# One-hots and row picks on VectorE: comparing with a broadcast tensor in place of a scalar, in a GNN layer

## The chip, the cores and the metric

The kernel runs on one core of a Trainium2 chip. Times are device microseconds of one execution. The profile is that of one execution; the runs without a profile are given as their median.

## The reference

A graph of 12500 nodes (32 features) and 200000 edges, sorted by destination. For each edge a perceptron of four layers (64, 128, 64, 32) is applied to the destination's row and the difference of source and destination rows. The results are averaged over each node's edges, added to x, and normalised.

```
msg = jnp.concatenate([x_i, x_j - x_i], axis=-1)      # x_i = x[dst], x_j = x[src]
h = relu(msg @ W1 + b1); h = relu(h @ W2 + b2); h = relu(h @ W3 + b3)
m = h @ W4 + b4
s = segment_sum(m, dst, num_segments=12500)
x = layernorm(x + s / maximum(cnt, 1)[:, None])
```

## The kernel before

The edges are worked through in 196 steps (`S_N`) of 1024 edges (`PE2`), in two kinds. In 136 gathered steps GpSimd fetches the first-layer row of each edge's source from `z_rows` by indirect DMAs, 128 edges each, eight per step (line 585, `gather`), into a ring `xj` of ten steps; it starts twelve steps ahead. In 60 sorted steps (`is_sorted`) the step's edges have been sorted by source in the prologue, and the source rows are selected by matmuls of blocks of x with one-hots in bfloat16, 480 of them (`build_hot`, L1380; eight pieces per step, cut in three groups, `PIECES`). Sorted steps lie three or four steps apart in `STEPS`, so a usual stretch is a triple of one sorted and two gathered steps.

The destination's part of layer 1 comes from a window of 42 nodes (84 in a sorted step) by a matmul with a "pick": a one-hot of dst, 126 partitions x 1024 edges, that VectorE makes from the row of int16 numbers `dstb` (`build_pick`, L1365 and L1367; `build_wide_pick`, L1371). Layers 2 and 3 follow on TensorE, with ScalarE evacuating. Then the messages are turned so that edges are on the partitions, copied by VectorE (`copy_layer3`, L1395), and summed into the window by a matmul with the "onehot" of the destinations, 8 tiles of 128 edges by 42 or 84 nodes (`build_onehot`, L1410; `build_whole_onehot`, L1418, in the first steps). `add_sums` (L1433) adds the window to `sums`. Layer 4, the mean and the normalisation come after all steps.

Each engine has its own queue, written out by hand and run in order; they wait for each other by semaphores alone. In step s TensorE does layer 1 of s, layers 2 and 3 around it, turns the messages of s-3 and sums those of s-4, and selects parts of the sorted step to come (L964). VectorE in step s copies the messages of s-3, builds the pick of s+1 and the onehot of s-3 (used by TensorE in step s+1), builds source one-hots for sorted steps up to three ahead (`hot_of`), and adds the sums of s-4. VectorE's `pick` and `onehot` have two buffers each. GpSimd waits only for `s_turned`, that TensorE has turned the rows it would overwrite.

```
build_pick(s + 1)
onehot_free(s - 3);  build_onehot(s - 3, (0, 1))
if is_sorted(s + 1): build_wide_pick(s + 1)
build_onehot(s - 3, (2, 3));  hot_of(s, 0)
build_onehot(s - 3, (4, 5));  hot_of(s, 1)
build_onehot(s - 3, (6, 7))
add_sums(s - 4);  hot_of(s, 2)
```

Of the kernel before, what the change touches and what calls it, by code (L numbers as in the profile page):

```python
# [9 lines left out]
ALU = mybir.AluOpType  # L10
# [6 lines left out]
P = 128  # L17
# [5 lines left out]
PT = 2 * UT  # L23
PE2 = PT * T
S_N = -(-E // PE2)
WIN = 84
KN = WIN // 2
K3 = 3 * KN
# [62 lines left out]
RX = 3  # L91
# [22 lines left out]
def build(nc, x, src, dst, W1, b1, W2, b2, W3, b3, W4, b4, consts, bounds, out):  # L114
# [3 lines left out]
    with ctx:  # L118
        def sb(name, shape, dt):
            return ctx.enter_context(nc.sbuf_tensor(name, shape, dt))  # L120

        def sem(name):
            return ctx.enter_context(nc.semaphore(name))

        def part(v, first, shape):
            cols = 1
            for n in shape:
                cols *= n
            names = "abcd"[:len(shape)]
            return v[:, first:first + cols].rearrange(  # L130
                f"p ({' '.join(names)}) -> p {' '.join(names)}", **dict(zip(names, shape)))
# [12 lines left out]
        node_off = sb("node_off", [P, 3], F32)  # L144
# [25 lines left out]
        onehot = part(region, 0, (2, PT, WIN))  # L170
        pick = part(region[:, :].bitcast(BF16), 4 * PT * WIN, (2, 2, PE2))[0:K3, :, :, :]
# [19 lines left out]
        dst_rel = sb("dst_rel", [P, S_N * PT], F32)  # L191
# [37 lines left out]
        dstb = sb("dstb", [K3, RX, PE2], I16)  # L229
# [69 lines left out]
        s_pick, s_oh, s_h3c, s_acc = sem("pick_built"), sem("onehot_built"), sem("layer3_copied"), sem("sums_added")  # L299
# [14 lines left out]
        def is_sorted(s):  # L314
            return STEPS[s] < SB
# [788 lines left out]
        def _(dve):  # L1104
# [160 lines left out]
            while size <= PE2:  # L1265
                j = size // 2
# [91 lines left out]
            def build_pick(s):  # L1358
                u, v = s % RX, s % 2
                dve.wait_ge(s_dwin[u], 16 * (s // RX + 1))  # L1360
                if s >= 2:
                    for h in range(2):
                        dve.wait_ge(s_l1[h], s - 1)
                if is_sorted(s):
                    nc.vector.tensor_scalar(pick[:, v, 0, :], dstb[:, u, :], node_off[0:K3, 1:2], None, ALU.is_equal)  # L1365
                else:
                    nc.vector.tensor_scalar(pick[:, v, 0, :], dstb[:, u, :], node_off[0:K3, 0:1], None, ALU.is_equal)\  # L1367
                        .then_inc(s_pick, 1)

            def build_wide_pick(s):  # L1370
                nc.vector.tensor_scalar(pick[:, s % 2, 1, :], dstb[:, s % RX, :], node_off[0:K3, 2:3], None, ALU.is_equal)\  # L1371
                    .then_inc(s_pick, 1)

            def build_hot(b, c):
                q = b * CN + c
                dve.wait_ge(s_spread[q % QE], 16 * (q // QE + 1))
                for i, piece in enumerate(PIECES):
                    if b and c == piece[0]:
                        dve.wait_ge(s_block, len(PIECES) * (b - 1) + i + 1)
                nc.vector.tensor_scalar(hot[:, q % QN, 0:CW[c]], spread[:, q % QE, 0:CW[c]], cst[:, C_PID:C_PID + 1], None,  # L1380
                                        ALU.is_equal).then_inc(s_hot, 1)
# [21 lines left out]
                if s == 0:  # L1403
                    dve.wait_ge(s_dst_st, 2 * 16)

            def build_onehot(s, tiles):
                v, n = s % 2, STEPS[s]
                nodes, w = (iota_s, WIN) if n < SB else (iota_g, KN)
                for j in tiles:
                    last = nc.vector.tensor_scalar(onehot[:, v, j, 0:w], nodes[:, :],  # L1410
                                                   dst_rel[:, n * PT + j:n * PT + j + 1], None, ALU.is_equal)
                if j == PT - 1:
                    last.then_inc(s_oh, 1)

            def build_whole_onehot(s):
                v, n = s % 2, STEPS[s]
# [25 lines left out]
            def hot_of(s, n):  # L1442
                for lead in (1, 2, 3):
                    if s >= AHEAD and s + lead < S_N and is_sorted(s + lead) and n < len(PIECES[3 - lead]):
                        build_hot(STEPS[s + lead], PIECES[3 - lead][n])
# [14 lines left out]
            def step(s):  # L1460
                if s < AHEAD + 3:
                    early_step(s)
                    return
                if s < S_N and is_sorted(s):
                    copy_x(s)
                if s <= S_N + 2:
                    copy_layer3(s - 3)
                if s + 1 < S_N:
                    build_pick(s + 1)
                if s <= S_N + 2:  # L1470
                    onehot_free(s - 3)
                    build_onehot(s - 3, (0, 1))
                if s + 1 < S_N and is_sorted(s + 1):
                    build_wide_pick(s + 1)
                if s <= S_N + 2:
                    build_onehot(s - 3, (2, 3))
                hot_of(s, 0)
                if s <= S_N + 2:
                    build_onehot(s - 3, (4, 5))
                hot_of(s, 1)  # L1480
                if s <= S_N + 2:
                    build_onehot(s - 3, (6, 7))
                add_sums(s - 4)
                hot_of(s, 2)

            build_pick(0)
            for s in range(AHEAD):
# [66 lines left out]
            for n in range(len(CHUNKS) + LAG + 1):  # L1554
                if n > LAG:
                    variance(n - LAG - 1)
                if n < len(CHUNKS):
                    c0, w = CHUNKS[n]
# [44 lines left out]
```

## Time and profile before

| | |
|---|---|
| median of three runs | 1553.71 us (1542.68 to 1553.79) |
| the profiled execution | 1556.37 us, its span 1554.5 us |
| TensorE busy (matmuls) | 1375.3 us, 88% |
| GpSimd busy | 1168.6 us, 75% |
| VectorE busy | 966.0 us, 62% |
| ScalarE busy | 605.6 us, 39% |
| TensorE's granted clock, mean | 0.937 of full speed |

The busy share is the time of the instructions that an engine runs; an engine that waits for a semaphore is idle. The rows name engines as PE (TensorE), DVE (VectorE), ACT (ScalarE), POOL (GpSimd) and SP (SyncE). Behind an arrow stands what ended an idle time. "Issue" is idle time in which an engine waited for nothing that the profile shows.

### The profile page before, as it was taken

What the parts mean: (1) busy time and instruction counts of PE and PEld (TensorE: products, weight loads), DVE (VectorE), ACT (ScalarE), POOL (GpSimd) and SP (SyncE); (2) the same over time, 40 slices, a digit from 0 to 9 for tenths busy, and PEclk for the clock granted to TensorE, in tenths of its full rate; (3) what the DMA queues carried; (4) which work ended last, traced back from release to release, by engine and by line L of the source; (5) the groups of instructions that cost most, each with busy time, mean ns of one, the idle gap of its engine ahead of it and who ended that gap; (6) DMA issues with size and microseconds to landing.
All of it is one profiled execution on the core that took longest, in us unless ns stands there. A gap on an engine that the chain in (4) does not pass through costs nothing.

```text
span 1554.5 us, 40899 instructions
## 1 busy us (share of the span) xinstructions
PE 1375.3 (88%) x14064; PEld 930.6 (60%) x14064; DVE 966.0 (62%) x3159; ACT 605.6 (39%) x952; POOL 1168.6 (75%) x1101
## 2 busy tenths in 40 slices
PE   3254999999999999999989999999899989999676
PEld 2112666666767766766756666666566656766443
DVE  5986566666666666666556666665556655666355
ACT  5354333443343443444333433434324343333323
POOL 4777777777777777777777777777777777777752
PEclk8566999999999999999999999999989998999868
DMA  7538977777767777777667777767657775775411
GB/s 183 163 88 188 296 232 228 220 223 225 226 202 233 232 225 220 224 214 228 185 176 224 209 225 215 213 201 203 196 173 233 209 217 171 233 221 158 105 30 44
DMA packets 197031, 306.55 MB, mean 197 GB/s; under 512 B 84519, under 2 KB 90010, under 8 KB 196257
## 3 DMA queue, kind: packets, MB, share of 16 engines
q1 hardware_dynamic: 161485, 267.17, 56.2%
q0 software_dynamic: 34656, 34.90, 10.5%
q8 instruction: 115, 1.88, 0.5%
q10 hardware_dynamic: 682, 1.85, 0.5%
q14 instruction: 93, 0.75, 0.2%
HBM read 289.68 MB, written 13.92 MB: 195 GB/s over the span
## 4 chain that ended last, share of the span: by engine, by line
POOL 66%; issue 20%; DVE 5%; PE 3%; DMA 3%; SPq 2%; ACT 0%; DVEq 0%; POOLq 0%; ACTq 0%
POOL xj L585 66%; DVE region L1290 1%; DVE region L1291 1%; DMA sums<-in_src 1%; SPq L524 1%; DMA x_rows<-x_p 1%; PE ps L964 1%; DMA xj<-z_rows,src_t 1%; DVE work L1156 0%; PE ps L1019 0%; PE ps L988 0%; DVE work L1162 0%; PE ps L996 0%; DMA region<-src_rows 0%; PE ps L1081 0%
## 5 line engine op out<-in xcount | busy, mean ns | idle before, releaser
L585 POOL DMA_INDIRECT xj<-z_rows,src_t x1043 | 1111.1, 1065 | 317.9 <-issue 317.0
L964 PEld LDWEIGHTS ps<-region,x_p 128*96 128x96 bf16 x6780 | 397.8, 126 | 53.8 <-issue 53.2
L964 PE MATMUL ps<-region,x_p 128*96 128x127 bf16 (+54 forms) x6780 | 418.6, 220 | 8.1 <-DVE region L1380 8.1
L731 ACT ACTIVATE work<-ps,b3s 128x512 f32<-128x512 f32 x196 | 134.7, 687 | 562.7 <-PE ps L996 554.7
L1380 DVE TENSOR_SCALAR region<-region,cst 128x1629 bf16<-128x1629 int16 x480 | 302.1, 630 | 13.3 <-DMA region<-src_rows 13.1
L1395 DVE COPY work<-ps 128x512 f32<-128x512 f32 x195 | 133.9, 687 | 271.2 <-PE ps L1004 268.9
L724 ACT ACTIVATE work<-ps,b2s 128x512 f32<-128x512 f32 x392 | 248.0, 683 | 69.8 <-PE ps L988 69.8
L716 ACT ACTIVATE work<-ps,b1s 128x512 f32<-128x512 f32 x196 | 134.7, 687 | 237.8 <-PE ps L901 237.5
L988 PE MATMUL ps<-work,w2s 64*128 64x512 f32 x784 | 224.9, 651 | 1.0 <-ACT work L716 0.9
L996 PE MATMUL ps<-work,w3s 128*64 128x512 f32 x784 | 213.3, 623 | 0.0
L1410 DVE TENSOR_SCALAR region<-iota_g,dst_rel 128x42 f32<-128x42 f32 x1056 | 206.7, 251 | 0.0
L919 PEld LDWEIGHTS ps<-cst,xj 128*128 128x128 f32 x544 | 60.2, 147 | 185.2 <-issue 185.1
L919 PE MATMUL ps<-cst,xj 128*128 128x128 f32 x544 | 93.3, 297 | 79.3 <-DMA xj<-z_rows,src_t 65.0
L988 PEld LDWEIGHTS ps<-work,w2s 64*128 64x128 f32 x784 | 59.9, 187 | 168.3 <-issue 111.9
L1019 PE MATMUL ps<-region,work 128*65 128x42 f32 x2176 | 156.2, 235 | 1.9 <-DVE sums L1433 1.9
L1019 PEld LDWEIGHTS ps<-region,work 128*65 128x65 f32 x2176 | 154.8, 145 | 3.1 <-issue 3.0
L1389 DVE CAST work<-ps 96x512 bf16<-96x512 f32 x60 | 41.2, 687 | 158.9 <-PE ps L964 153.2
L1433 DVE TENSOR_TENSOR sums<-sums,ps 65x42 f32 (+1 forms) x332 | 65.6, 198 | 108.5 <-DVE sums L1433 97.1
L1004 PE MATMUL ps<-cst,work 128*128 128x128 f32 x784 | 131.6, 292 | 0.0
L1004 PEld LDWEIGHTS ps<-cst,work 128*128 128x128 f32 x784 | 86.0, 146 | 33.9 <-issue 33.1
L1410 DVE TENSOR_SCALAR region<-iota_s,dst_rel 128x84 f32<-128x84 f32 x480 | 101.7, 268 | 0.0
L901 PE MATMUL ps<-region,ywin 126*64 126x512 bf16 x512 | 94.1, 403 | 6.4 <-DVE region L1367 6.4
(156 smaller groups left out, 810.1 us busy)
## 6 DMA issues: line engine op xcount, KB each, us to landing
dstb<-dst_rows SPq DMA_DIRECT2D x196, 252.0 KB
region<-src_rows SPq DMA_DIRECT2D x120, 391.2 KB
region<-src_rows SPq DMA_DIRECT2D x60, 407.2 KB
region<-src_rows SPq DMA_DIRECT2D x60, 403.2 KB
region<-src_rows SPq DMA_DIRECT2D x60, 376.2 KB
region<-src_rows SPq DMA_DIRECT2D x60, 375.8 KB
region<-src_rows SPq DMA_DIRECT2D x60, 374.0 KB
region<-src_rows SPq DMA_DIRECT2D x60, 366.2 KB
```

Source lines behind the costliest of these rows:

```text
L585: pool.indirect_dma_start(out=xj[:, u, j % UT, j // UT, 0:w], out_offset=None, in_=rows, in_offset=bass.IndirectOffsetOnAxis(ap=cols[:, j: ...
L716: nc.scalar.activation(h1[:, v, :], p_h1, ACT.Relu, bias=b1s[:, 0:1]).then_inc(s_r1, 1)
L724: nc.scalar.activation(h2[:, v, h, :], p_h2[:, h, :], ACT.Relu, bias=b2s[:, 0:1]).then_inc(s_r2[h], 1)
L731: nc.scalar.activation(h3[:, v, :], p_h3, ACT.Relu, bias=b3s[:, 0:1]).then_inc(s_r3, 1)
L919: turned = nc.tensor.matmul(to[:, t * T:(t + 1) * T], xj[:, u, t, :, :].rearrange("p h f -> p (h f)"), ident, start=t == 0, stop=True, is_ ...
L964: chosen = nc.tensor.matmul(ps[0:XP, XBANK[h], lo - h * UE:hi - h * UE], xb[:, a, :], hot[:, q % QN, at + lo:at + hi], start=not begun[h], ...
L988: nc.tensor.matmul(p_h2[:, h, :], w2s[r:r + H1, :], h1[r:r + H1, s % 2, :], start=True, stop=True).then_inc(s_l2[h], 1)
L996: nc.tensor.matmul(p_h3[h * H3:(h + 1) * H3, :], w3s[:, :], h2[:, s % 2, h, :], start=True, stop=True).then_inc(s_l3, 1)
L1004: turned = nc.tensor.transpose(p_ht[:, t * T:(t + 1) * T], h3[:, s % 2, t * T:(t + 1) * T], ident)
L1019: summed = nc.tensor.matmul(p_agg[:, h * KN:(h + 1) * KN], h3t[:, v, t, h, :], onehot[:, v, j, 0:KN], start=t == 0, stop=t == UT - 1)
L1380: nc.vector.tensor_scalar(hot[:, q % QN, 0:CW[c]], spread[:, q % QE, 0:CW[c]], cst[:, C_PID:C_PID + 1], None, ALU.is_equal).then_inc(s_hot, 1)
L1410: last = nc.vector.tensor_scalar(onehot[:, v, j, 0:w], nodes[:, :], dst_rel[:, n * PT + j:n * PT + j + 1], None, ALU.is_equal)
```

## The change

A pick was made by `tensor_scalar`: the row of dst numbers, compared with a scalar of each partition (`node_off`). It is now made by `tensor_tensor`, with the same column of `node_off` broadcast along the 1024 elements as second tensor. A onehot was made by eight `tensor_scalar`, one for each tile. It is now made by two `tensor_tensor` of four tiles each, with the node numbers broadcast over the tiles and `dst_rel` broadcast over the nodes. The source one-hots (L1380) stay as they are, but their places between the others change; in the step before a sorted step, which has two rounds of them in place of three, the first stands behind both halves of the onehot and the second behind the adding of sums.

```diff
-                    nc.vector.tensor_scalar(pick[:, v, 0, :], dstb[:, u, :], node_off[0:K3, 1:2], None, ALU.is_equal)
+                    nc.vector.tensor_tensor(pick[:, v, 0, :], dstb[:, u, :],
+                                            node_off[0:K3, 1:2].to_broadcast([K3, PE2]), ALU.is_equal)
                 else:
-                    nc.vector.tensor_scalar(pick[:, v, 0, :], dstb[:, u, :], node_off[0:K3, 0:1], None, ALU.is_equal)\
+                    nc.vector.tensor_tensor(pick[:, v, 0, :], dstb[:, u, :],
+                                            node_off[0:K3, 0:1].to_broadcast([K3, PE2]), ALU.is_equal)\
                         .then_inc(s_pick, 1)
 
             def build_wide_pick(s):
-                nc.vector.tensor_scalar(pick[:, s % 2, 1, :], dstb[:, s % RX, :], node_off[0:K3, 2:3], None, ALU.is_equal)\
+                nc.vector.tensor_tensor(pick[:, s % 2, 1, :], dstb[:, s % RX, :],
+                                            node_off[0:K3, 2:3].to_broadcast([K3, PE2]), ALU.is_equal)\
                     .then_inc(s_pick, 1)
...
-            def build_onehot(s, tiles):
+            def build_onehot(s, j0, j1):
                 v, n = s % 2, STEPS[s]
                 nodes, w = (iota_s, WIN) if n < SB else (iota_g, KN)
-                for j in tiles:
-                    last = nc.vector.tensor_scalar(onehot[:, v, j, 0:w], nodes[:, :],
-                                                   dst_rel[:, n * PT + j:n * PT + j + 1], None, ALU.is_equal)
-                if j == PT - 1:
-                    last.then_inc(s_oh, 1)
+                made = nc.vector.tensor_tensor(onehot[:, v, j0:j1, 0:w],
+                                               nodes[:, :].unsqueeze(1).to_broadcast([P, j1 - j0, w]),
+                                               dst_rel[:, n * PT + j0:n * PT + j1].unsqueeze(2).to_broadcast([P, j1 - j0, w]),
+                                               ALU.is_equal)
+                if j1 == PT:
+                    made.then_inc(s_oh, 1)
...
                 if s <= S_N + 2:
                     onehot_free(s - 3)
-                    build_onehot(s - 3, (0, 1))
+                    build_onehot(s - 3, 0, PT // 2)
                 if s + 1 < S_N and is_sorted(s + 1):
                     build_wide_pick(s + 1)
+                else:
+                    hot_of(s, 0)
                 if s <= S_N + 2:
-                    build_onehot(s - 3, (2, 3))
-                hot_of(s, 0)
-                if s <= S_N + 2:
-                    build_onehot(s - 3, (4, 5))
-                hot_of(s, 1)
-                if s <= S_N + 2:
-                    build_onehot(s - 3, (6, 7))
+                    build_onehot(s - 3, PT // 2, PT)
+                if s + 1 < S_N and is_sorted(s + 1):
+                    hot_of(s, 0)
+                else:
+                    hot_of(s, 1)
                 add_sums(s - 4)
-                hot_of(s, 2)
+                if s + 1 < S_N and is_sorted(s + 1):
+                    hot_of(s, 1)
+                else:
+                    hot_of(s, 2)
```

## Rows read from the trace of the kernel before

**Rows 1.** The page: busy time of engines, chain that ended last, one costly group.
```profile
PE 1375.3 (88%) x14064; PEld 930.6 (60%) x14064; DVE 966.0 (62%) x3159; ACT 605.6 (39%) x952; POOL 1168.6 (75%) x1101
...
POOL 66%; issue 20%; DVE 5%; PE 3%; DMA 3%; SPq 2%; ACT 0%; DVEq 0%; POOLq 0%; ACTq 0%
...
L1380 DVE TENSOR_SCALAR region<-region,cst 128x1629 bf16<-128x1629 int16 x480 | 302.1, 630 | 13.3 <-DMA region<-src_rows 13.1
```

**Rows 2.** Groups of instructions by form, GpSimd; busy, mean | idle before.
```profile
L585 POOL DMA_INDIRECT xj<-z_rows,src_t x1043 | 1111.1, 1065 | 317.9 <-issue 317.0 <-PE ps L919 0.6 <-DMA xj<-z_rows,src_t 0.3
L585 POOL DMA_INDIRECT xj<-in_x,src_t x40 | 46.1, 1153 | 30.0 <-DVE src_t L1122 18.1 <-issue 11.6 <-DMA z_rows<-work 0.3
```

**Rows 3.** Timeline of GpSimd, first 120 us: start, duration, instruction, idle before.
```profile
21.97 2.51 POOL L585 DMA_INDIRECT xj<-in_x,src_t  x1 [0.30 <-issue]
...
93.51 2.56 POOL L585 DMA_INDIRECT xj<-z_rows,src_t  x1 [0.30 <-issue]
...
116.78 1.55 POOL L585 DMA_INDIRECT xj<-z_rows,src_t  x1 [0.30 <-issue]
118.64 0.94 POOL L585 DMA_INDIRECT xj<-z_rows,src_t  x1 [0.30 <-issue]
```

**Rows 4.** Timeline of VectorE at the same times.
```profile
21.38 2.29 DVE L1129 TENSOR_TENSOR sums<-sums,base_p 68x2048 f32<-68x2048 int32 x1
...
93.43 3.55 DVE L1191 TENSOR_TENSOR region<-region,x_p 125x1600 f32<-125x1600 f32 x2
...
116.30 1.22 DVE L1208 TENSOR_TENSOR region<-region 60x1024 f32<-60x1024 int32 x1
...
118.68 1.22 DVE L1210 TENSOR_TENSOR region<-region 60x1024 f32<-60x1024 f32 x1
```

**Rows 5.** Timeline of GpSimd in the steady part.
```profile
264.47 1.36 POOL L585 DMA_INDIRECT xj<-z_rows,src_t  x1 [0.30 <-issue]
...
270.06 1.40 POOL L585 DMA_INDIRECT xj<-z_rows,src_t  x1 [0.31 <-issue]
```

**Rows 6.** Timeline of VectorE over one triple of steps.
```profile
254.88 0.69 DVE L1389 CAST work<-ps 96x512 bf16<-96x512 f32 x1 [2.46 <-PE ps L964]
...
264.42 0.60 DVE L1380 TENSOR_SCALAR region<-region,cst 128x1503 bf16<-128x1503 int16 x1
267.85 0.69 DVE L1395 COPY work<-ps 128x512 f32<-128x512 f32 x1 [2.83 <-PE ps L1004]
...
269.85 0.64 DVE L1380 TENSOR_SCALAR region<-region,cst 128x1613 bf16<-128x1613 int16 x1
...
275.12 0.69 DVE L1389 CAST work<-ps 96x512 bf16<-96x512 f32 x1 [2.47 <-PE ps L964]
```

**Rows 7.** Groups of instructions by form, VectorE.
```profile
L1410 DVE TENSOR_SCALAR region<-iota_g,dst_rel 128x42 f32<-128x42 f32 x1056 | 206.7, 251 | 0.0
...
L1410 DVE TENSOR_SCALAR region<-iota_s,dst_rel 128x84 f32<-128x84 f32 x480 | 101.7, 268 | 0.0
...
L1367 DVE TENSOR_SCALAR region<-dstb,node_off 126x1024 bf16<-126x1024 int16 x136 | 65.5, 482 | 3.4 <-DMA dstb<-dst_rows 3.3
...
L1418 DVE TENSOR_TENSOR region<-iota_g,dst_rel 128x336 f32<-128x336 f32 x4 | 2.0, 497 | 0.0
```

**Rows 8.** Windows, line 585 alone: window, length, busy (instructions), clock, DMA, GB/s.
```profile
0.00:150.00 150.00, 102.95 (x92) 0.65 0.63 155
200.00:700.00 500.00, 390.26 (x361) 1.00 0.75 224
```

**Rows 9.** Windows, all engines: window, length, PE, PEld, DVE, ACT, POOL, clock, DMA.
```profile
200.00:700.00 500.00, 500.00 (x5417) 344.44 (x5416) 326.45 (x1115) 201.97 (x321) 390.26 (x361) 1.00 0.75 224
700.00:1500.00 800.00, 737.62 (x7583) 504.51 (x7580) 466.71 (x1605) 296.47 (x466) 620.47 (x590) 0.96 0.67 195
```

**Rows 10.** Timeline of TensorE, the step before a sorted one.
```profile
273.27 1.72 PE L964 MATMUL ps<-region,x_p 128*96 128x144 bf16 x29
```

**Rows 11.** The chain that ended last, behind the last gather: start, duration, what.
```profile
1518.97 1.29 DVE region L1410 x8
```

## Prediction

> **What bounds the kernel now.** I began with the page: TensorE 88% busy, GpSimd 75%, VectorE 62%, and yet the chain that ended last is two thirds GpSimd's line 585, the indirect DMAs that gather the source rows, with "issue" as most of the rest [rows 1]. So I asked for that line's groups: 1083 gathers, and before them no idle time but what is called issue, 317.9 us, or 0.30 us for each [rows 2, 5]. GpSimd is never held up by its ring of buffers. But for the 18.1 us before the first, it does nothing but gathers, one every (1111.1 + 46.1 + 317.9 + 30.0 - 18.1) / 1083 = 1.37 us, 1487 us in all [rows 2]. What is left of the span is the first 19 us and 48 us of draining behind the last.
>
> The windows by stage show who follows whom [rows 9]. From 200 to 700 us TensorE is busy 500.0 of 500 us: it lives on the gathers stored ahead, and takes 16 per 20.24 us (three steps; the cast that opens such a triple is at 254.88 and 275.12 [rows 6]), more than GpSimd delivers in that time. From 700 us it is busy 737.6 of 800: the store is empty and it waits. The end is therefore the sum of the gathers' times, and TensorE has about 62 us of idle time that a quicker GpSimd could take back.
>
> Next I asked why one gather takes 0.94 us and another 2.56. The undisturbed form is 0.94, so 1083 of them would take 1022 us; they took 1111.1 + 46.1 = 1157 us [rows 2]. The excess is 135 us, and it is the quantity that this change touches. Laid beside VectorE's rows the excess has one pattern. A gather that starts while VectorE is inside certain instructions ends late by what is left of that instruction, less about 0.13 us. For a one-hot of the sources (L1380, scalar form): it runs 264.42 to 265.02, the gather starts at 264.47, and takes 1.36 instead of 0.94; 0.55 - 0.13 = 0.42, as seen [rows 5, 6]. For a tensor_tensor with both inputs in SBUF it is the same: L1129, from 21.38 for 2.29, against the gather at 21.97, gives 1.70 - 0.13 = 1.57, and it took 2.51, which is 1.57 too long. L1191 (two of 1.82, from 93.43) against the gather at 93.51: 2.56. L1208 (116.30, 1.22) against 116.78: 0.74 - 0.13 = 0.61, and it took 1.55 [rows 3, 4]. L1129 has a broadcast second operand, as the new instructions have. A tensor_tensor that starts after the gather has started does no harm: 118.64 takes 0.94 with L1210 starting at 118.68 [rows 3, 4]. So what counts is for how long VectorE is inside such an instruction, and long ones count by the square: of length l, less 0.13, each costs on average (l-0.13)²/2 divided by the gathers' spacing of 1.37, if gathers come at random.
>
> **The change part by part.** (1) Picks. 256 of them (136 + 60 + 60; the two forms not shown have the same 0.48 us) go from the scalar form, 0.48 us for 1024 elements, to tensor_tensor, for which the nearest row is L1208, 60x1024, at 1.22 [rows 4, 7]. VectorE's own bill: 256 x 0.74 = +189 us. GpSimd's bill: now 256 x 0.35²/2/1.37 = 11 us, then 256 x 1.09²/2/1.37 = 111 us. So +100. Bounds: 0 below, if gathers always fell between picks; 256 x 1.09 = 279 above, if each pick caught a gather at its very start. I take the mean, as 1.09 of 1.37 makes nearly every pick catch one.
>
> (2) One-hots of the destinations. 1056 + 480 instructions of 0.25 and 0.27 us become 264 of 128x168 and 120 of 128x336 elements. L1418 is the second size, at 0.50 [rows 7]; 168 elements less is 0.17 less by the step from 336 to 1024 elements (0.72 us for 688), 0.33. VectorE: 308 us now, 264 x 0.33 + 120 x 0.50 = 147 then, -161. With the picks VectorE gains 28 us of busy time on 966, which its idle 38% takes [rows 1]. GpSimd: these short instructions stand back to back behind the source one-hots, and a gather held by one of those is often held by the next as well: the gather at 270.06 starts inside L1380 (269.85, 0.64 us), of which 0.43 - 0.13 = 0.30 is left, and is late by 0.46, till the one-hot behind it is over [rows 5, 6]. How much that is in all comes out as a remainder: 135 us, less the 16 before 150 us (102.95 busy for 92 gathers [rows 8]), less 11 for the picks, less the source one-hots by the square, 480 x (0.63-0.13)²/2/1.37 = 44 [rows 1], leaves 64. After the change the one-hots alone: 264 x 0.20²/2/1.37 + 120 x 0.37²/2/1.37 = 10. A tensor_tensor right behind another was not seen to hold a gather longer (93.51 is late by the rest of the first of two L1191s alone [rows 3, 4]). So -54; bounds 0 (long ones chain as the short ones did) and -64.
>
> (3) Order. The halves now stand as half, source one-hot, half, source one-hot; in the step before a sorted one the last source one-hot goes behind the adding of sums. That queue is VectorE's alone; the DMAs are issued by SP. Behind the pick on VectorE stand the one-hots and the source one-hots, for which TensorE waits a step later. The tightest: copy at 267.85, done 268.46; pick 1.14, half 0.31, wide pick 1.14, half 0.31, source one-hot 0.53, sums 0.15 + 0.75 + 0.15, source one-hot 0.6, so ready near 273.5 [rows 6]. TensorE begins this piece, 29 matmuls in 1.72 us, at 273.27 and comes to its second chunk near 274.1 [rows 10]. It fits by 0.6 us and costs nothing. The phase helps a little: a gather let go by the end of a pick is followed by one 0.94 - 0.13 + 0.30 = 1.12 us later, past the step's first source one-hot, which ends 0.9 us after the pick. Of 180 such at 0.091 us each, four fifths would be 13 us; I count half, -7, with 0 and -13 as bounds.
>
> (4) The drain. One-hots lie on the chain behind the last gather, a round of eight at 1.29 us and two rounds of six after it [rows 11]; two instructions of 0.25 us of spacing do a round. -2.
>
> Sum: +100 - 54 - 7 - 2 = +37 us. The profiled execution took 1556.4 us with a span of 1554.5, so it would come to 1593; against the median of 1553.7 the same addition gives 1591.
>
> [...]
>
> **The rivals.** A: the tensor form frees GpSimd. Then the picks' 11 and the one-hots' 64 are gone: -75, stopped by TensorE, which has 62 us to give and would sit near 1.27 us per gather. About -50 to -62: 1495 to 1504. For it: everything now between gathers and VectorE in the steady part is scalar form, so no steady row shows a tensor form at work. Against it: three of three rows in the prologue [rows 3, 4]. It decides from the first pick on. [...]
>
> B: phase. Gathers are not random; GpSimd and VectorE repeat each 20.24 us, and the number of gathers in a period tends to a whole one. A whole number absorbs what changes: as long as the extra wait per triple (now 50 us over 361 gathers [rows 8], 0.14 each, some 2 us per triple) stays below the next step, gathers per period stay as they are. If that holds in most stretches, the time is within 15 us of before: 1540 to 1568. The same if the long picks keep the source one-hots from being hit at all (-44 beside the +37). Chance 0.18.
>
> C: forms chain as the scalar ones did. Then the -54 falls away, +91: 1645. Chance 0.08, and half of it is inside my range.
>
> D: VectorE becomes late for TensorE, at the second source one-hot of (3). It decides once the 0.6 us are used up and the triple also exceeds GpSimd's 16 x 1.4 = 22 us, 1.8 us above TensorE's own 20.24. 1 us beyond that costs 59 us. Chance 0.03, as the queue above is counted row by row.
>
> **How the numbers follow.** My forecast holds with 0.59, A 0.12, B 0.18, C 0.08, D 0.03. Executions here spread over 11 us, so 1% or 15.5 us is about what can be told from nothing. Faster by over 1%: A and a little of B, 0.14. Within 1%: most of B and the low edge of my own sum, 0.18. Slower: 0.68. The range: the bounds of the picks alone are far wider, but the mean over 256 cannot reach them; it runs from B's middle to most of C, 1542 to 1638. The likeliest case's own range is 1570 to 1625.
>
> **What the profile after would show.** The pick lines as TENSOR_TENSOR of 1.2 us x256; one-hots x384 at 0.33 and 0.50; VectorE near 990 us busy. The gathers' mean at 1.10 us or more instead of 1.07, with fewer of 1.1 to 1.4 and many between 1.2 and 2.0, and those starting inside a pick and ending with it. Issue before each still 0.30. TensorE idle some 40 us more from the middle on. I am wrong if gathers that start inside a pick take 0.94 (then A), or if their mean stays at 1.07 with the waits merely moved (then B).

## The result, and the profile after

The kernel after takes 1701.8 us (median of four runs, 1696.6 to 1704.9) against 1553.75 before: a ratio of 1.097, with an interval of 1.091 to 1.103. The forecast was 1591. The direction was right, the size four times too small: 148 us measured, 37 forecast.

The page after, engines and chain:

```profile
PE 1433.0 (84%) x14064; PEld 979.9 (58%) x14064; DVE 1026.0 (60%) x2007; ACT 606.9 (36%) x952; POOL 1311.6 (77%) x1101
...
POOL 71%; issue 19%; DVE 5%; PE 2%; DMA 2%; DVEq 0%; ACT 0%; SPq 0%; POOLq 0%; ACTq 0%
```

Groups by form, GpSimd, and then VectorE's picks and onehots (busy, mean | idle before):

```profile
L585 POOL DMA_INDIRECT xj<-z_rows,src_t x1043 | 1253.9, 1202 | 317.9 <-issue 317.0 <-DMA xj<-z_rows,src_t 0.6 <-PE ps L919 0.3
L585 POOL DMA_INDIRECT xj<-in_x,src_t x40 | 46.2, 1156 | 30.5 <-DVE src_t L1122 18.6 <-issue 11.9
```

```profile
L1368 DVE TENSOR_TENSOR region<-dstb,node_off 126x1024 bf16<-126x1024 int16 x136 | 165.0, 1213 | 2.1 <-DMA dstb<-dst_rows 2.1
...
L1412 DVE TENSOR_TENSOR region<-iota_g,dst_rel 128x168 f32<-128x168 f32 x264 | 85.5, 327 | 0.0
...
L1412 DVE TENSOR_TENSOR region<-iota_s,dst_rel 128x336 f32<-128x336 f32 x120 | 59.3, 497 | 0.0
```

The gathers' own time went from 1157.2 [rows 2] to 1253.9 + 46.2 = 1300.1 us, +142.9, and the profiled span from 1554.5 to 1698.1, +143.6. So the whole loss is in how long a gather takes; issue before the gathers is the same 317 us.

The windows show that TensorE follows [rows 9]: from 200 to 700 us it was busy all the time, and now isn't. What it waits for is a gather's rows (148.3 us at L919; the same row had 65.0 before). It is busy for longer in all (1433 for 1375), at a mean granted clock of 0.896 for 0.937, but it doesn't hold GpSimd up: of the gathers' idle time 0.3 us ends with TensorE.

```profile
200.00:700.00 500.00, 468.76 (x4875) 323.75 (x4872) 317.85 (x608) 185.78 (x294) 401.56 (x324) 0.96 0.69 202
```

```profile
L919 PE MATMUL ps<-cst,xj 128*128 128x128 f32 x544 | 99.5, 312 | 162.6 <-DMA xj<-z_rows,src_t 148.3 <-DVE work L1332 14.3
```

I then laid each of the 1083 gathers beside VectorE's instructions, and sorted its time over 0.944 us by what VectorE was inside when the gather started, with more than 0.13 us of that instruction left:

| VectorE is inside | before: gathers, us over | after: gathers, us over |
|---|---|---|
| a pick | 91, 13.7 | 231, 217.2 |
| a source one-hot | 200, 60.6 | 126, 34.1 |
| a onehot | 52, 23.7 | 14, 2.8 |
| nothing | 590, 14.9 | 552, 2.3 |
| other instructions | 150, 21.9 | 160, 21.4 |
| sum | 134.9 | 277.8 |

Everything but the picks fell by 60.6 us, as much as the prediction's parts (2) and (3) said together. The picks rose by 203.5. Of their 217.2 us, 101 are the rest of the pick itself, less 0.13 us, summed over the 231. The other 116 come after the pick's end, and the prediction had nothing for them. 57 gathers account for 106 of these, and all 57 start inside a pick that is built during a sorted step, where 58 do: such a gather is mostly kept until the last source one-hot of the row of instructions behind the pick is over. None of the 173 that start inside another pick is kept more than 0.3 us beyond it. The timeline of GpSimd, and of VectorE under it, has both kinds:

```profile
503.61 1.95 POOL L585 DMA_INDIRECT xj<-z_rows,src_t  x1 [0.30 <-issue]
...
512.67 1.22 POOL L585 DMA_INDIRECT xj<-z_rows,src_t  x1 [0.30 <-issue]
...
520.67 3.00 POOL L585 DMA_INDIRECT xj<-z_rows,src_t  x1 [0.30 <-issue]
```

```profile
503.44 1.22 DVE L1368 TENSOR_TENSOR region<-dstb,node_off 126x1024 bf16<-126x1024 int16 x1
504.58 0.33 DVE L1412 TENSOR_TENSOR region<-iota_g,dst_rel 128x168 f32<-128x168 f32 x1
504.82 0.62 DVE L1383 TENSOR_SCALAR region<-region,cst 128x1565 bf16<-128x1565 int16 x1
...
511.86 1.22 DVE L1365 TENSOR_TENSOR region<-dstb,node_off 126x1024 bf16<-126x1024 int16 x1
...
519.72 1.21 DVE L1368 TENSOR_TENSOR region<-dstb,node_off 126x1024 bf16<-126x1024 int16 x1
520.86 0.50 DVE L1412 TENSOR_TENSOR region<-iota_s,dst_rel 128x336 f32<-128x336 f32 x1
521.27 0.64 DVE L1383 TENSOR_SCALAR region<-region,cst 128x1629 bf16<-128x1629 int16 x1
521.83 0.50 DVE L1412 TENSOR_TENSOR region<-iota_s,dst_rel 128x336 f32<-128x336 f32 x1
522.25 0.60 DVE L1383 TENSOR_SCALAR region<-region,cst 128x1496 bf16<-128x1496 int16 x1
522.77 0.19 DVE L1437 TENSOR_TENSOR sums<-sums,ps 65x42 f32 x1
```

The gather at 512.67 follows the rule of [rows 3 to 6]: the pick ends at 513.08, 0.41 - 0.13 = 0.28 later, and 0.94 + 0.28 = 1.22. The one at 520.67 starts when the pick has 0.26 us left, so it should take 1.07. It takes 3.00: 2.06 over, that is, until 522.73, which is 0.12 before the end of the second source one-hot (522.85). Between them lie four instructions back to back, and all of them kept it. The one at 503.61 should take 0.94 + 1.05 - 0.13 = 1.86 and takes 1.95; that small excess, which 115 gathers have, is taken up at the end.

### The profile page after: what moved, and what is told of

The parts are those of the page before. It is cut to its first block, busy times and chain, and to the rows that moved or that the text cites. A ratio compares the mean times of both kernels' runs of the same rounds, so it can differ in the third digit from the quotient of the medians.

```text
span 1698.1 us, 39747 instructions
## 1 busy us (share of the span) xinstructions
PE 1433.0 (84%) x14064; PEld 979.9 (58%) x14064; DVE 1026.0 (60%) x2007; ACT 606.9 (36%) x952; POOL 1311.6 (77%) x1101
## 4 chain that ended last, share of the span: by engine, by line
POOL 71%; issue 19%; DVE 5%; PE 2%; DMA 2%; DVEq 0%; ACT 0%; SPq 0%; POOLq 0%; ACTq 0%
POOL xj L585 71%; DVE region L1290 1%; DVE region L1291 1%; DMA sums<-in_src 1%; PE ps L1019 0%; DVE work L1156 0%; DVE work L1162 0%; DMA xj<-z_rows,src_t 0%; DVEq L1435 0%; DMA work<-sums 0%; DVE region L1368 0%; DMA dstb<-dst_rows 0%; PE ps L988 0%; POOL region L617 0%; PE ps L1091 0%
## 5 line engine op out<-in xcount | busy, mean ns | idle before, releaser
L585 POOL DMA_INDIRECT xj<-z_rows,src_t x1043 | 1253.9, 1202 | 317.9 <-issue 317.0
L964 PEld LDWEIGHTS ps<-region,x_p 128*96 128x96 bf16 x6780 | 419.2, 131 | 55.4 <-issue 47.5
L964 PE MATMUL ps<-region,x_p 128*96 128x127 bf16 (+54 forms) x6780 | 440.1, 225 | 9.6 <-DVE region L1383 9.5
L919 PE MATMUL ps<-cst,xj 128*128 128x128 f32 x544 | 99.5, 312 | 162.6 <-DMA xj<-z_rows,src_t 148.3
L919 PEld LDWEIGHTS ps<-cst,xj 128*128 128x128 f32 x544 | 64.4, 155 | 267.9 <-issue 267.8
L1019 PEld LDWEIGHTS ps<-region,work 128*65 128x65 f32 x2176 | 169.9, 157 | 3.1 <-issue 3.0
L1019 PE MATMUL ps<-region,work 128*65 128x42 f32 x2176 | 169.7, 245 | 1.9 <-DVE sums L1437 1.9
L1368 DVE TENSOR_TENSOR region<-dstb,node_off 126x1024 bf16<-126x1024 int16 x136 | 165.0, 1213 | 2.1 <-DMA dstb<-dst_rows 2.1
L1004 PE MATMUL ps<-cst,work 128*128 128x128 f32 x784 | 140.4, 306 | 0.0
L1004 PEld LDWEIGHTS ps<-cst,work 128*128 128x128 f32 x784 | 91.7, 153 | 37.4 <-issue 36.6
L1412 DVE TENSOR_TENSOR region<-iota_g,dst_rel 128x168 f32<-128x168 f32 x264 | 85.5, 327 | 0.0
```

The costliest lines, as they stand in the source:

```text
L585: pool.indirect_dma_start(out=xj[:, u, j % UT, j // UT, 0:w], out_offset=None, in_=rows, in_offset=bass.IndirectOffsetOnAxis(ap=cols[:, j: ...
L919: turned = nc.tensor.matmul(to[:, t * T:(t + 1) * T], xj[:, u, t, :, :].rearrange("p h f -> p (h f)"), ident, start=t == 0, stop=True, is_ ...
L964: chosen = nc.tensor.matmul(ps[0:XP, XBANK[h], lo - h * UE:hi - h * UE], xb[:, a, :], hot[:, q % QN, at + lo:at + hi], start=not begun[h], ...
L1004: turned = nc.tensor.transpose(p_ht[:, t * T:(t + 1) * T], h3[:, s % 2, t * T:(t + 1) * T], ident)
L1019: summed = nc.tensor.matmul(p_agg[:, h * KN:(h + 1) * KN], h3t[:, v, t, h, :], onehot[:, v, j, 0:KN], start=t == 0, stop=t == UT - 1)
L1368: nc.vector.tensor_tensor(pick[:, v, 0, :], dstb[:, u, :], node_off[0:K3, 0:1].to_broadcast([K3, PE2]), ALU.is_equal)\
```

## The experiments

Beside the twelve the kernel before ran at 1550.3 to 1555.3 us. "Held" is the sum of the gathers' time over 0.944 us; it is 135 before and 278 after. Theory H in the expectations is that the time goes into holds like that of the gather at 520.67, kept 2.06 us through five instructions: those that stand back to back hand a hold on, and the gather is let go where VectorE comes to one that doesn't hold it.

**1 and 2: each half alone.** The picks back in scalar form in the kernel after, and, in the kernel before, the picks alone in tensor form.

The first on the kernel after (all three picks alike); the second is its reverse, on the kernel before:

```diff
-    nc.vector.tensor_tensor(pick[:, v, 0, :], dstb[:, u, :], node_off[0:K3, 0:1].to_broadcast([K3, PE2]), ALU.is_equal)
+    nc.vector.tensor_scalar(pick[:, v, 0, :], dstb[:, u, :], node_off[0:K3, 0:1], None, ALU.is_equal)
```

> The changed kernel with its picks back in the scalar form (0.48 us each); one-hots by two tensor_tensor, new order. [...] Rival R (the tensor form of the one-hots, or the new order, is what makes VectorE late or holds the gathers): stays above 1600.

Measured: 1573.3 us, 1.016 (1.009 to 1.022) of before. The picks are worth 128 us, so it isn't rival R's time, but the rest isn't a gain either: 23 us are lost. Held: 146, of which 135 by gathers that start outside a pick, where that was 121 before and 61 after. The gathers that the picks no longer catch are caught behind them, 25 of them by a source one-hot that hands on through the onehot to the next one, 1.35 us each. GpSimd, then VectorE:

```profile
503.82 2.30 POOL L585 DMA_INDIRECT xj<-z_rows,src_t  x1 [0.30 <-issue]
```

```profile
503.73 0.64 DVE L1380 TENSOR_SCALAR region<-region,cst 128x1629 bf16<-128x1629 int16 x1
504.29 0.49 DVE L1409 TENSOR_TENSOR region<-iota_s,dst_rel 128x336 f32<-128x336 f32 x1
504.70 0.60 DVE L1380 TENSOR_SCALAR region<-region,cst 128x1496 bf16<-128x1496 int16 x1
```

503.82 + 2.30 - 0.94 = 505.18, and the last of the three ends at 505.30.

> The kernel before with its picks alone in the tensor form; one-hots by eight scalar forms, old order. Theory H: picks bring about 115 us as single holds, the hand-over into the one-hots behind them as much again or more, since the chain of scalar one-hots and source one-hots behind a pick is as long as in the changed kernel; the 64 us of old chains stay: 1700 to 1780. Rival L (only a tensor_tensor of 336 elements behind a pick lets the hold go on; its length or shape is the cause): single holds alone, 1640 to 1670.

Measured: 1639.2 us, 1.057 (1.053 to 1.061). That is not the 1700 to 1780 of the theory, but the single holds of rival L. Held: 214. 246 gathers start inside a pick and are held 130 us, 117 of them the rest of the pick: here a pick lets go at its own end, also in the sorted steps, where four scalar onehots follow:

```profile
261.25 1.94 POOL L585 DMA_INDIRECT xj<-z_rows,src_t  x1 [0.30 <-issue]
```

```profile
261.16 1.21 DVE L1368 TENSOR_TENSOR region<-dstb,node_off 126x1024 bf16<-126x1024 int16 x1
262.29 0.92 DVE L1413 TENSOR_SCALAR region<-iota_s,dst_rel 128x84 f32<-128x84 f32 x4
```

1.12 - 0.13 = 0.99 was left, and 0.94 + 0.99 = 1.93. So the handing on behind picks needs the other half of the change, the tensor onehots. Each half alone costs 23 us (onehots and order) or 89 (picks), against the kernel before beside them; together they cost 148.

**3 and 4: what carries the hold on.** First the copying of the layer-3 messages, which reads PSUM, put between the pick and the onehot in sorted steps; then the sorted onehots in quarters of 168 elements, to see if their length does it.

Both on the kernel after, the second at the top of `build_onehot`:

```diff
-                if s <= S_N + 2:
+                turned = s < S_N and is_sorted(s)
+                if s <= S_N + 2 and not turned:
                     copy_layer3(s - 3)
...
                     build_pick(s + 1)
+                if s <= S_N + 2 and turned:
+                    copy_layer3(s - 3)
...
+                if STEPS[s] < SB and j1 - j0 > 2:
+                    build_onehot(s, j0, j0 + 2)
+                    build_onehot(s, j0 + 2, j1)
+                    return
```

> The changed kernel; in sorted steps copy_layer3 (input in PSUM) stands between the pick and the first one-hot in place of before the pick. No work is added. Theory H: the 60 gathers that start inside a sorted step's pick are let go at its end, in place of 1.92 us later: about 60 x 1.9 = 114 us less, a little given back where a later link of the chain catches another gather: 1590 to 1625. Rival: if it was lateness of VectorE and not the hand-over, 1700 or more, as TensorE gets this copy 1.1 us later.

Measured: 1686.9 us, 1.085 (1.079 to 1.090). The pick does let go now, for 47 of the 50 gathers caught there, but the time isn't won:

```profile
517.95 1.40 POOL L585 DMA_INDIRECT xj<-z_rows,src_t  x1 [0.30 <-issue]
519.65 2.20 POOL L585 DMA_INDIRECT xj<-z_rows,src_t  x1 [0.30 <-issue]
```

```profile
517.32 1.21 DVE L1368 TENSOR_TENSOR region<-dstb,node_off 126x1024 bf16<-126x1024 int16 x1
518.45 0.68 DVE L1398 COPY work<-ps 128x512 f32<-128x512 f32 x1
519.05 0.49 DVE L1412 TENSOR_TENSOR region<-iota_s,dst_rel 128x336 f32<-128x336 f32 x1
519.46 0.64 DVE L1383 TENSOR_SCALAR region<-region,cst 128x1629 bf16<-128x1629 int16 x1
520.02 0.50 DVE L1412 TENSOR_TENSOR region<-iota_s,dst_rel 128x336 f32<-128x336 f32 x1
520.44 0.60 DVE L1383 TENSOR_SCALAR region<-region,cst 128x1496 bf16<-128x1496 int16 x1
```

The gather at 517.95 takes 0.94 + 0.58 - 0.13, as the rule says. The next one, 0.30 us after it, falls into the first source one-hot and is kept to the end of the second: 51 such, 1.26 us each, 64 us. The expectation took a hold away and didn't ask where the gather after it would land.

> The changed kernel with the onehot of a sorted step in four tensor_tensor of 128x168 in place of two of 128x336, same order. Theory H: the pick's hold is handed on as before whatever their length: 1695 to 1715. Rival L (the length of 336 is what lets the gather miss its turn, as gathered steps with 168 don't chain): the 1.92 us for each sorted step go: 1590 to 1625.

Measured: 1699.3 us, 1.094 (1.090 to 1.099), the chain of holds as before: 53 gathers are kept 1.99 us beyond the pick. The length of the onehots isn't the cause.

**5 and 6: is it the hold, or VectorE being later?** A pick in the scalar form that also writes its sum runs as long as the tensor form (1.27 us against 1.21). And in the gathered steps, a second copy from PSUM ahead of the first, as the sorted steps have.

Both on the kernel after; the first for all three picks alike, the second in `copy_layer3`:

```diff
+        picked = sb("picked", [P, 3 * S_N], F32)
...
+    nc.vector.tensor_scalar(pick[:, v, 0, :], dstb[:, u, :], node_off[0:K3, 0:1], 0.0, ALU.is_equal,
+                            ALU.add, accum_out=picked[0:K3, 3 * s + 0:3 * s + 1])
...
+                if twice:
+                    nc.vector.tensor_copy(x_t[:, s % 2, :, :].rearrange("p t n -> p (t n)"), p_ht[:, 0:4 * NP])
...
-                    copy_layer3(s - 3)
+                    copy_layer3(s - 3, not (s < S_N and is_sorted(s)))
```

> The changed kernel with each pick made by a scalar form that also writes out its sum over the row. [...] VectorE should need some 1.2 us for it, as for the tensor form, so VectorE is as late as in the changed kernel, but with one tensor input. Theory H (the second input of the tensor form holds the gathers): gathers that start inside a pick take 0.94; what is left are source one-hots and one-hots as with the short scalar picks: 1540 to 1580. Rival V (lateness of VectorE, whatever it holds): 1680 to 1710.

Measured: 1577.3 us, 1.014 (1.010 to 1.019). VectorE is busy for 1040.9 us, more than after, and 124 us are gone. The group of the picks, then a gather that starts 0.07 us into one of them, and the pick:

```profile
L1369 DVE TENSOR_SCALAR_CACHE_REDUCE region<-dstb,node_off 126x1024 bf16<-126x1024 int16 x136 | 172.4, 1268 | 2.0 <-DMA dstb<-dst_rows 2.0
```

```profile
500.59 0.94 POOL L586 DMA_INDIRECT xj<-z_rows,src_t  x1 [0.31 <-issue]
```

```profile
500.52 1.27 DVE L1366 TENSOR_SCALAR_CACHE_REDUCE region<-dstb,node_off 126x1024 bf16<-126x1024 int16 x1
```

195 gathers start inside such a pick, and 173 of them take their 0.94 us. So the loss is the hold, not VectorE's time, and rival D is out. That a second input is what holds isn't shown: the source one-hots, scalar forms with one tensor input, hold here too (221 gathers, 59 us). Held: 159; the long holds start in the onehot behind the pick now, or up to 0.15 us before it (36 of 1.86 us).

> The changed kernel; gathered steps copy 500 columns of the turned messages once more, from PSUM into a tile that nobody reads, before copy_layer3, so that two PSUM copies stand ahead of their pick as in sorted steps. In the changed kernel a gather inside a sorted step's pick was held through all that follows (1.92 us more), one inside a gathered step's pick only to its end. [...] Rival: two copies have nothing to do with it: 1690 to 1720.

Measured: 1687.4 us, 1.088 (1.084 to 1.092). This is the rival's time. The picks of the gathered steps let go at their end as before (none of 175 gathers is kept more than 0.3 us beyond it), so the copies ahead of a pick aren't what hands a hold on.

**7 to 11: order.** The next kernel has scalar picks, tensor onehots, and the instructions that read PSUM placed between those that hold.

Its `step(s)`, on the kernel after (`add_sums` takes the half that it adds):

```diff
-                if s <= S_N + 2:
-                    copy_layer3(s - 3)
-                if s + 1 < S_N:
+                if s + 1 < S_N and not is_sorted(s + 1):
                     build_pick(s + 1)
                 if s <= S_N + 2:
+                    copy_layer3(s - 3)
                     onehot_free(s - 3)
                     build_onehot(s - 3, 0, PT // 2)
                 if s + 1 < S_N and is_sorted(s + 1):
-                    build_wide_pick(s + 1)
-                else:
-                    hot_of(s, 0)
+                    build_pick(s + 1)
+                add_sums(s - 4, 0)
+                hot_of(s, 0)
                 if s <= S_N + 2:
                     build_onehot(s - 3, PT // 2, PT)
                 if s + 1 < S_N and is_sorted(s + 1):
-                    hot_of(s, 0)
-                else:
-                    hot_of(s, 1)
-                add_sums(s - 4)
-                if s + 1 < S_N and is_sorted(s + 1):
-                    hot_of(s, 1)
-                else:
-                    hot_of(s, 2)
+                    build_wide_pick(s + 1)
+                add_sums(s - 4, 1)
+                hot_of(s, 1)
+                hot_of(s, 2)
```

The other four have no new lines. e8_tensor_picks_cut is this one with the picks in tensor form, e10_accum_picks_cut with those of e5_picks_accum, e11_scalar_onehots_cut with the onehots in scalar form. e9_order_alone is the kernel before, all in scalar form, with the order of the kernel after.

> Scalar picks, one-hots by two tensor forms, and an order in which an instruction with an input in PSUM (copy_layer3, or one half of add_sums) stands between most of those that hold gathers. Theory H: the chain of source one-hot, one-hot, source one-hot (25 gathers of 1.35 us with scalar picks in the changed order) is cut, holds are single: excess of 135 in the kernel before falls to 90 to 110: 1510 to 1545. Rival P (the phase between gathers and VectorE's period sets how many are caught, so an order can't be judged by its chains): 1550 to 1600.

Measured: 1504.9 us, 0.969 (0.967 to 0.972): faster than both kernels, and than was expected. Held: 84. How much of this comes from the rows being cut, and how much from where the gathers now happen to start, isn't separated. TensorE is busy all of the time from 200 to 700 us again, and line 585 has 24% of the chain that ended last, where GpSimd had 66% [rows 1]. The window:

```profile
200.00:700.00 500.00, 500.00 (x5418) 344.62 (x5416) 281.90 (x670) 201.51 (x321) 384.75 (x379) 1.00 0.77 225
```

> The kernel of e7_cut with the tensor picks: all of the change's instructions, in the order that puts instructions with a PSUM input between. If my account of the 148 us is right, what the hand-over adds (49 gathers x 1.92 us) is gone and the single holds of the picks stay: e7_cut's 88 us of excess, less its 5 us at picks, plus 256 x (0.43 to 0.55) = 110 to 140: about 105 to 135 above e7_cut's 1505: 1605 to 1645. If single holds are worth little and the hand-over was all: 1520 to 1560.

Measured: 1688.6 us, 1.084 (1.079 to 1.089), held 273: 44 us above the expected range. GpSimd, then VectorE:

```profile
546.38 2.18 POOL L585 DMA_INDIRECT xj<-z_rows,src_t  x1 [0.30 <-issue]
```

```profile
545.92 0.69 DVE L1392 CAST work<-ps 96x512 bf16<-96x512 f32 x1 [2.55 <-PE ps L964]
546.53 1.21 DVE L1368 TENSOR_TENSOR region<-dstb,node_off 126x1024 bf16<-126x1024 int16 x1
```

The gathers that start inside a pick are held 102 us, nearly all of it the rest of the pick. 43 more gathers start in the cast just ahead, as here, and are still caught by the pick, 1.24 us each: 547.74 - 0.13 + 0.94 = 548.55. That speaks against the prediction's "a tensor_tensor that starts after the gather has started does no harm" [rows 3, 4]: 0.04 us after it did none there, 0.15 us after it does here. Another 51 gathers start in a source one-hot and are held on through the onehot behind it, 1.29 us each. The expectation had neither of these two groups, 53 and 66 us.

> The kernel before with scalar picks and scalar one-hots, but in halves of four and in the order of the changed kernel: the order alone. If the 20 us by which e1_picks_scalar lies above the kernel before come from the tensor one-hots: 1540 to 1560. If they come from the order or the phase it brings: 1565 to 1590.

Measured: 1552.2 us, 0.997 (0.995 to 1.000). The change's order costs nothing by itself, with the scalar forms.

> e7_cut with the picks that also write their sum (1.27 us, no hold seen in e5). 5 us of holds at picks go, TensorE is already busy all of the time in the middle, so 1498 to 1515 if VectorE's later picks cost nothing; over 1520 if VectorE is now late for TensorE.

Measured: 1585.8 us, 1.019 (1.014 to 1.024), held 163. A miss: picks that hold nothing, in the best order, and 81 us slower than scalar picks. 79 of the 81 are held time, so it isn't VectorE being late. 38 gathers that start in the first half onehot of a sorted step take 2.8 us. GpSimd, then VectorE:

```profile
1435.34 2.74 POOL L586 DMA_INDIRECT xj<-z_rows,src_t  x1 [0.30 <-issue]
```

```profile
1435.23 0.49 DVE L1413 TENSOR_TENSOR region<-iota_s,dst_rel 128x336 f32<-128x336 f32 x1
1435.64 0.19 DVE L1440 TENSOR_TENSOR sums<-sums,ps 65x42 f32 x1
1435.75 0.64 DVE L1384 TENSOR_SCALAR region<-region,cst 128x1629 bf16<-128x1629 int16 x1
1436.31 0.50 DVE L1413 TENSOR_TENSOR region<-iota_s,dst_rel 128x336 f32<-128x336 f32 x1
1436.73 0.19 DVE L1440 TENSOR_TENSOR sums<-sums,ps 65x42 f32 x1
1436.84 1.13 DVE L1384 TENSOR_SCALAR region<-region,cst 128x1496 bf16<-128x1496 int16 x2
```

Let go at the first onehot's end it would have taken 0.94 + 0.38 - 0.13 = 1.19. It takes 2.74, and ends at 1438.08, 0.12 behind the last source one-hot, although an adding of sums, which reads PSUM, stands right behind the onehot. So the short adds (0.19 us) didn't cut this row: 38 of the 41 gathers that start at this place are held 1.83 us, 70 us in all. In experiment 7 the row is the same, 18 gathers start in this onehot, and all are let go at its end; most of them start with 0.22 us of it left, and most of those here with 0.43.

> e7_cut with the one-hots by eight scalar forms. If the order alone cuts the holds: 1500 to 1520. If one-hots by two tensor forms have their own part, as four short scalar forms in a row keep a gather waiting (up to four hand-overs): 1525 to 1545.

Measured: 1641.9 us, 1.055 (1.050 to 1.060), held 222. Also a miss, and in part at the same place: of 37 gathers that start in the last of the four onehots ahead of that add, 34 are held on behind it, 1.61 us each, 55 us in all. The same scalar instructions take 1554 us in the order of before, 1552 in that of the change and 1642 in this one. Which forms are used and in which order can't be added up.

**12: the place.** Only the sixty picks that are built in a sorted step go back to scalar form.

```diff
e12_sixty_scalar, on the kernel after, in build_pick
+                    if s > 0 and is_sorted(s - 1):
+                        nc.vector.tensor_scalar(pick[:, v, 0, :], dstb[:, u, :], node_off[0:K3, 0:1], None, ALU.is_equal)\
+                            .then_inc(s_pick, 1)
+                    else:
```

> The kernel after, with only those sixty picks back in scalar form that are built while a sorted step is worked on (the pick of the first step behind it). In the kernel after 49 of these held a gather for 2.24 us on average, through the onehots and source one-hots to the next instruction that reads PSUM, 112 us in all. If that hand-over belongs to the place (long pick, then onehot and source one-hot back to back), these 112 us go, and what comes back in their place is what the kernel with all picks scalar shows there, about 25 holds of 1.35 us = 34 us: 1701 - 112 + 34 = some 1625, range 1610 to 1650. The other 196 picks stay tensor form and let go at their own end as before. Rival: the held time goes elsewhere, since the gathers that are freed here reach the picks of the other steps more often or are handed on from the onehots, as in the kernel with the new order and tensor picks (1689): then 1665 to 1700.

Measured: 1621.5 us, 1.045 (1.041 to 1.049); held 198. Of the 148 us lost, 80 hang on these sixty of 256 picks. Of the 57 holds that went far beyond a pick's end, 6 are left; in their place stand 42 of 1.31 us from a source one-hot on (55 us, not 34).

```profile
L585 POOL DMA_INDIRECT xj<-z_rows,src_t x1043 | 1173.9, 1126 | 317.9 <-issue 317.0 <-DMA xj<-z_rows,src_t 0.6 <-PE ps L919 0.3
```

## Why the prediction was wrong in size

**The bound** was right. The end is the sum of the gathers' times: +142.9 us of gathers, +143.6 us of span.

**Part (1), the picks, +100.** The mechanism and the price that it named were right: picks of 1.21 us, 231 gathers caught by 256 picks, and the rests of the picks sum to 101 us where 111 were worked out. The step that failed is the one that prices a hold by the instruction that it starts in: "each costs on average (l-0.13)²/2 divided by the gathers' spacing". In the kernel after the hold goes on behind the pick, by 116 us in all; forecast and measurement are 111 us apart.

**Part (2), the onehots, -54.** With part (3), -61 was forecast, and 60.6 us are gone outside the picks, but that agreement is luck. Experiment 1 has the same onehots in the same order without the long picks. By the prediction's own terms (-54, -7, -2) it should have been 63 us faster than before, and it is 23 us slower, with 135 us held outside the picks. Experiment 2 has the long picks with scalar onehots, and there 84 us are held outside the picks. So the fall from 121 to 61 isn't the onehots' own: long picks catch gathers that would otherwise start in a source one-hot, which the prediction has only under rival B. The step behind the -54 that failed is its sentence "a tensor_tensor right behind another was not seen to hold a gather longer". It rested on one pair, the two L1191s, and was carried over to onehots that stand between picks and source one-hots. Experiment 2 shows that with scalar onehots there the picks let go (117 of 130 us are their own rest); the gathers kept on in the kernel after are kept by tensor onehots and source one-hots in turn. The prediction had inferred holds handed on by scalar forms (a remainder of 64 us), took the removal of that as a gain, and didn't ask what a hold of up to 1.1 us would meet there.

**Part (3), order and phase, -7**: experiment 9 finds nothing for the order alone, with scalar forms. TensorE's slack of 0.6 us costs nothing, as said: VectorE's longer picks without holds (experiment 5) give 1577 us, as scalar ones do (1573). **Part (4), the drain, -2**: 48.4 us lie behind the last gather, against 48.2 before, so nothing. Of the signs to look for, picks of 1.21 us and onehots of 0.33 and 0.50 us came as said; VectorE is busy 1026 us, not 990, and the gathers' mean is 1.20 us.

**The rivals.** A (the tensor form frees GpSimd) is refuted by the 231 gathers. (Its lower edge, 62 us below the median, is 1492 and not 1495; nothing hangs on it.) What A says holds for a later moment of a gather alone, where tensor picks made 9 of 649 late (below). B's whole numbers weren't seen: gathers in 500 us fell from 361 to 324. Its other half, long picks that keep gathers out of the source one-hots, is seen: 200 gathers and 60.6 us there before, 126 and 34.1 after. C (the forms chain as the scalar ones did) named the mechanism, with 0.08, and priced it as the mere loss of the -54; the loss was 116 us on top, with the fall outside the picks kept. D is out by experiment 5.

**What stays open** is when a hold is handed on at the boundary of two instructions. In the kernel after it is for all 58 gathers that start inside a pick of a sorted step, and for none of the 173 inside another pick by more than 0.3 us, though in both a tensor onehot starts 0.08 us before the pick's recorded end. The form of that onehot isn't what decides: five of the 58 have the onehot of a gathered step behind them, and four of the 173 that of a sorted step. Nor is it how far the pick has come: 0.15 to 1.18 us of it are left in the one group, 0.15 to 1.26 in the other. Length (experiment 4) and the copies ahead (6) aren't it either. A copy of 0.68 us from PSUM in between ends it in 47 of 50 cases (3); the adding of sums, 0.19 us, did so at some places and not at others (10, 11). Nothing tried here separates the two any further, and experiments 10 and 11, 71 and 97 us beyond what was expected of them, show that with what is known here the order that loses can't be named in advance.

## What to carry to other kernels

Where indirect DMAs on GpSimd set the end, price a VectorE instruction by what it does to them and not by its own time: 187 us more of picks cost VectorE nothing that mattered, and the holds cost 148. Price the whole row of instructions that stand back to back, from the one that catches a gather to the next long copy from PSUM (one of 0.68 us ended it in 47 of 50 cases; the adds of 0.19 us in all of 76 at one place and in 3 of 41 at another), ask also where the gather behind a hold will land, and measure several orders, since the costs of two edits don't add (23 and 89 gave 148; another order of the best forms gave -46). The form that went best here is the shortest: scalar form for the long rows, few tensor instructions for the many short ones, and instructions that read PSUM between them. That is a measured best and not a rule: with one form changed in the same order (experiments 10 and 11) 81 and 137 us of it are lost.

## What the runs showed of the hardware

**A gather can be held at two moments.** In the kernel after, gathers that end late end at one of two distances behind a VectorE instruction: 0.82 us, or 0.12 us. The first fits a gather held at its start, with 0.82 of its 0.94 us still to do, the second one held 0.12 us before its end. Of the 278 us of the kernel after all but 1 us has a gather's end at one of these distances; of the 135 us of the kernel before 27 us have not, most of them where scalar onehots stand in the row, and these stay unexplained. The first moment lasts a little beyond the recorded start: of 116 gathers with a tensor pick beginning up to 0.16 us after them, 63 are late, and of 77 with one beginning 0.16 to 0.23 us after them, 4. The second moment is met by the source one-hots, in scalar form, and hardly by the tensor picks: over the fourteen traces, of 335 gathers not held at their start with a source one-hot beginning 0.23 to 0.42 us after them, all are late, 330 of them ending 0.12 us behind it; of 649 with a tensor pick beginning 0.23 to 1.0 us after them, 9 are late. The gather at 503.61 above is both: let go by the pick, then caught by the source one-hot that ends at 505.44, so that it ends at 505.56.

**A form that held next to nothing.** The scalar form that also writes its sum takes 1.27 us for 1024 elements, where the plain one takes 0.48, and lets gathers through (173 of 195 in experiment 5; in experiment 10 the 210 that start in one are over by 2.7 us together).

**Time that a gather is kept can exceed any one instruction**: 2.06 us at 520.67, through five instructions of which the longest is 1.21.

**A short instruction that reads PSUM doesn't always end a hold.** Between a pick and a source one-hot the adding of sums (0.19 us) ended it for all of 76 gathers in experiment 8, between a onehot and a source one-hot for all of 18 in experiment 7, and for 3 of 41 and 3 of 37 in experiments 10 and 11.
